# Attention scores in one-bank halves, one PSUM bank for weighing, three work banks, and a new order of steps

**Trace summary.** The page is one execution under the profiler, slowest core; times in us unless marked ns, Lnnn a source line. Parts: engine busy times, 40 slices in busy tenths (PEclk is TensorE's granted clock), DMA queues, the critical chain, the costliest instruction groups (busy, mean ns, idle before and its releaser), DMA issues.

```text
span 2492.2 us, 49538 instructions
## 1 busy us (share of the span) xinstructions
PE 2363.5 (95%) x18862; PEld 1745.2 (70%) x18862; DVE 1568.9 (63%) x2673; ACT 1120.0 (45%) x1761; POOL 517.7 (21%) x1120
## 2 busy tenths in 40 slices
PE   6999999999998999999999999999999999999976
PEld 4777777777776676777767677777777677777654
DVE  6757576666757657466675676666665757576422
ACT  3344445544444535435353544444453544545422
POOL 4211113222212222121113122111222212121100
PEclk9999999999999999999999999999999999999987
DMA  7412122321211132212111331121222312211100
GB/s 214 149 39 61 41 64 63 92 64 51 70 49 48 50 83 67 71 53 70 44 53 53 92 85 50 40 74 53 66 71 60 79 48 62 57 49 40 39 18 22
DMA packets 164233, 159.13 MB, mean 64 GB/s; under 512 B 17824, under 2 KB 162720, under 8 KB 162976
## 3 DMA queue, kind: packets, MB, share of 16 engines
q1 hardware_dynamic: 164000, 155.97, 22.9%
HBM read 35.71 MB, written 4.19 MB: 16 GB/s over the span
## 4 chain that ended last, share of the span: by engine, by line
PE 71%; issue 12%; DVE 8%; ACT 3%; DVEq 2%; POOL 2%; POOLq 1%; SPq 1%; DMA 1%; ACTq 0%
PE work L1078 17%; PE work L1069 13%; PE unit L1139 8%; PE out L1161 7%; PE unit L1111 7%; PE unit L1107 5%; PE unit L1135 4%; DVE neg_max L954 4%; PE work L1060 3%; PE work L1276 2%; ACT probs L739 1%; PE unit L1131 1%; PE work L1306 1%; DVE hidden_t L974 1%; DVEq L873 1%
## 5 line engine op out<-in xcount | busy, mean ns | idle before, releaser
L954 DVE TENSOR_REDUCE neg_max<-unit 128x4 f32<-128x1024 f32 (+1 forms) x640 | 727.2, 1163 | 286.6 <-PE unit L1111 281.5
L739 ACT ACTIVATE probs<-unit 128x1024 f32<-128x1024 f32 (+1 forms) x640 | 606.8, 980 | 474.1 <-PE unit L1139 471.2
L1078 PE MATMUL work<-par,hidden_t 128*128 128x256 f32 x1792 | 416.8, 382 | 5.3 <-ACT hidden_t L694 2.2
L1111 PE MATMUL unit<-key_stack,query_stack 96*128 96x256 bf16 x2048 | 350.8, 276 | 23.1 <-issue 8.2
L1078 PEld LDWEIGHTS work<-par,hidden_t 128*128 128x128 f32 x1792 | 332.1, 190 | 55.3 <-ACT hidden_t L694 4.8
L1139 PE MATMUL unit<-query_stack,key_stack 99*128 99x256 bf16 x2048 | 345.7, 276 | 11.0 <-ACT probs L739 4.3
L1069 PE MATMUL work<-tok_t,par 128*128 128x256 f32 x1408 | 335.6, 386 | 3.0 <-ACT tok_t L694 1.9
L1111 PEld LDWEIGHTS unit<-key_stack,query_stack 96*128 96x128 bf16 x2048 | 191.9, 99 | 142.4 <-DVE neg_max L954 23.1
L1069 PEld LDWEIGHTS work<-tok_t,par 128*128 128x128 f32 x1408 | 260.8, 193 | 40.8 <-ACT tok_t L694 4.5
L1161 PE MATMUL out<-probs,values 128*17 128x256 f32 x4096 | 269.2, 386 | 1.2 <-ACT probs L739 1.1
L1139 PEld LDWEIGHTS unit<-query_stack,key_stack 99*128 99x128 bf16 x2048 | 192.5, 98 | 73.9 <-ACT probs L739 14.6
(11 more groups left out here) (163 smaller groups left out, 3293.7 us busy)
## 6 DMA issues: line engine op xcount, KB each, us to landing
query_stack<-query_pieces SPq DMA_DIRECT2D x480, 128.0 KB, 2.4
key_stack<-key_pieces SPq DMA_DIRECT2D x384, 128.0 KB, 2.4
tok_t<-in_x_features SPq DMA_DIRECT2D x16, 256.0 KB, 2.7
c_in<-in_ctx SPq DMA_DIRECT2D x16, 256.0 KB, 3.0
ctx_t<-in_ctx_features SPq DMA_DIRECT2D x16, 256.0 KB, 3.0
x_in<-in_x SPq DMA_DIRECT2D x16, 256.0 KB, 3.2
m_in<-in_mask_self SPq DMA_DIRECT2D x16, 256.0 KB, 3.1
m_in<-in_mask_cross SPq DMA_DIRECT2D x16, 256.0 KB, 3.1
```

Of the source, the lines that this page charges most:

```text
L739: a_.activation(probs[:, n % PROB_BUFS, :, :, 0:width(l)], bank[:, :, :, 0:width(l)], ACT.Exp, scale=SCALE[l]).then_inc(exped, 1)
L954: v.tensor_reduce(neg_max[:, n % HALVES, :, 2 * (u % 4):2 * (u % 4) + 2], bank[:, :, :, 0:width(l)], AX.X, ALU.max, negate=True).then_inc( ...
L1078: last = pe.matmul(bank[:, t, :], src[:, t * P:(t + 1) * P], weight, start=(n == 0), stop=(n == len(parts) - 1))
L1111: last = pe.matmul(bank[:, t, i, 0:n], queries[0:ROWS, h, t * P:(t + 1) * P], keys[0:ROWS, 0 if l == "l2" else h, columns(l, t)], start=ma ...
```

**Old kernel.**

- time, median of 3: 2492.68 us (2490.92 to 2495.97)
- profiled execution, time: 2494.33 us
- its span: 2492.2 us
- TensorE busy: 2363.5 us, 95%
- VectorE busy: 1568.9 us, 63%
- ScalarE busy: 1120.0 us, 45%
- GpSimd busy: 517.7 us, 21%
- mean granted TensorE clock: 0.983

**Computes.**

```python
q = heads(x_q @ wq + bq); k = heads(x_kv @ wk + bk); v = heads(x_kv @ wv + bv)
scores = jnp.einsum('bqhd,bkhd->bhqk', q, k) * scale
attn = jax.nn.softmax(scores, axis=-1)
out = jnp.einsum('bhqk,bkhd->bqhd', attn, v).reshape(B, S, 256)
return residual + out @ wo + bo
```

**Modification.** A score unit was one tile of two banks, filled, read and released as a whole. Now each of its halves (`t` in the `max` steps, `k` in the `exp` steps) is a bank of its own with its own semaphore of being filled, and is reduced or exponentiated by its own instruction; there are four such banks instead of two pairs. `maxed` and `exped` count halves. The weighed values have one bank instead of two, shared by `out0` and `out1` of all batches, and the bank freed is a third work bank. `weigh` waits for the first halves of its probabilities before its first products and for the second halves before its second ones. `ORDER`, `CHAIN`, `BESIDE` and `SETUP_STEPS` are changed as well.

```diff
-UNIT_BUFS = 2
+UNIT_BUFS = 4
 PROB_BUFS = 4
-WORK = 2
+OUTS = 1
+WORK = 3
...
-    "l1.exp3 l1.weigh0 l1.exp4 l1.exp5 l1.weigh1 l1.exp7 l1.exp6 l1.weigh2 l1.out0 l1.weigh3 l1.out1 l1.mix0 "
...
+    "l1.exp2 l1.weigh0 l1.exp4 l1.exp5 l1.weigh1 l1.out0 l1.exp7 l1.exp6 l1.weigh2 l1.weigh3 l1.out1 l1.mix1 "
...
-        unit_psum = [ps(f"unit{i}", [P, T, 2, S]) for i in range(UNIT_BUFS)]
-        out_psum = [ps(f"out{a}", [P, 2, S]) for a in range(2)]
+        unit_psum = [ps(f"unit{i}", [P, 2, S]) for i in range(UNIT_BUFS)]
+        out_psum = [ps(f"out{a}", [P, 2, S]) for a in range(OUTS)]
         work_psum = [ps(f"work{i}", [P, 2, S]) for i in range(WORK)]
...
-        def wait_free_unit(pe, key):
-
-            n = UNIT_NO.place[key] % UNIT_BUFS
-            before = UNIT_NO.earlier(key, UNIT_BUFS)
-            if before and before[2][:3] == "max":
-                pe.wait_ge(maxed, MAX_NO.upto(before))
-            elif before:
-                pe.wait_ge(exped, EXP_NO.upto(before))
-            return unit_psum[n], unit_filled[n]
...
+        def wait_free_unit(pe, key, half):
+
+            n = T * UNIT_NO.place[key] + half
+            if n >= UNIT_BUFS:
+                before, part = UNIT_NO.keys[(n - UNIT_BUFS) // T], (n - UNIT_BUFS) % T
+                if before[2][:3] == "max":
+                    pe.wait_ge(maxed, T * MAX_NO.place[before] + part + 1)
+                else:
+                    pe.wait_ge(exped, T * EXP_NO.place[before] + part + 1)
+            return unit_psum[n % UNIT_BUFS], unit_filled[n % UNIT_BUFS]
...
-                        a_.activation(probs[:, n % PROB_BUFS, :, :, 0:width(l)], bank[:, :, :, 0:width(l)], ACT.Exp,
-                                      scale=SCALE[l]).then_inc(exped, 1)
+                        for k in range(T):
+                            bank = wait_full_unit(act, key, k)
+                            a_.activation(probs[:, n % PROB_BUFS, k, :, 0:width(l)], bank[:, :, 0:width(l)], ACT.Exp,
+                                          scale=SCALE[l]).then_inc(exped, 1)
...
-                        a_.copy(out_t(b, l)[:, 0:2, :], out_psum[0][:]).then_inc(out_taken, 1)
+                        a_.copy(out_t(b, l)[:, 0:2, :], out_psum[OUT_NO.place[key] % OUTS][:]).then_inc(out_taken, 1)
...
-                        v.tensor_reduce(neg_max[:, n % HALVES, :, 2 * (u % 4):2 * (u % 4) + 2], bank[:, :, :, 0:width(l)],
-                                        AX.X, ALU.max, negate=True).then_inc(maxed, 1)
+                        for t in range(T):
+                            bank = wait_full_unit(dve, key, t)
+                            v.tensor_reduce(neg_max[:, n % HALVES, t, 2 * (u % 4):2 * (u % 4) + 2], bank[:, :, 0:width(l)],
+                                            AX.X, ALU.max, negate=True).then_inc(maxed, 1)
...
-                    before = OUT_NO.earlier((b, l, f"out{g // 2}"), 2)
+                    before = OUT_NO.earlier(out, OUTS)
                     if before:
                         pe.wait_ge(out_taken, OUT_NO.upto(before))
-                pe.wait_ge(exped, max(EXP_NO.upto((b, l, f"exp{2 * g + k}")) for k in range(2)))
                 for k in range(T):
+                    pe.wait_ge(exped, max(T * EXP_NO.place[b, l, f"exp{2 * g + i}"] + k + 1 for i in range(2)))
```

More of the change, by code:

```diff
@@ L84 @@
 CHAIN = (
[3 rows of a table removed]
-    "self.values self.mix1 self.mix0 self.outT self.proj self.ln self.lnb self.lnT cross.q cross.qsplit cross.max0 "
[14 rows of a table removed]
[3 rows of a table added]
+    "self.values self.mix0 self.mix1 self.outT self.proj self.ln self.lnb self.lnT cross.q cross.qsplit cross.max0 "
[14 rows of a table added]
 )
 BESIDE = (
-    "self.loadc self.loadct self.loadx self.loadm self.inputs self.loadm2 self.ctxln l2.keys l2.ksplit self.negc "
+    "self.loadc self.loadct self.loadx self.loadm self.inputs self.ctxln self.loadm2 l2.keys l2.ksplit self.negc "
     "self.ctxlnb self.ctxnT cross.ksplit l1.keys l1.ksplit l3.keys l3.ksplit "
@@ L119 @@
 SETUP_STEPS = (
-    "par0 par1 fold wo_self par4 wo_cross columns_l1 par5 par6 turn_wo par8 par7 row_l2 par3 columns_l3 par2 row_l1 "
-    "row_l3 turn_bo bg wg "
+    "par0 par1 fold wo_self wo_cross par5 columns_l1 turn_wo par4 par6 row_l2 par7 par8 columns_l3 row_l1 row_l3 "
+    "turn_bo par3 par2 bg wg "
 ).split()
 ORDER = (
-    "0AAAAss0As00AA1AAABsBABss00A000B21000B10001ss0B000B0B11B0s010B00sBA010001010sB0C0111010C110s111C01s0"
-    "C1200ss11s11210C0112000s0101s000s10210C1021022101B000102002122012000C102C2C202022202110C122201001101"
@@ L126 @@
[L126 to L155, removed]
@@ L156 @@
-    "fdeffddefddfddfdfddfeefddffdOeOdddddeddeffedfdfdefffdfffefdeffdffffdfddffffffeffedffeefdfffedfeefeef"
-    "fffeeefeefeddffefePPefeeffeedffPffffffffefPfffeefeffeffffefffffeffefeffeeffeefefffffffffffeffeffffff"
-    "fffffffffffdfffffffffffffefffffffffffffffffffffffffffffffffff"
+    "0ssAAA1A0As00s1sAABAsB0000A100BA000B01s0020BA00s00B011s0A010011A100001000s1110s10111s0110s120C10B10C"
+    "s1B11101B101111B0CC2020100100s0C0s0001Cs00220C01022210B020220B00B202010212220220s2222010100s11020101"
@@ new lines @@
+    "011102211220CCC2001111DA1102A1101110021211s111Cs1001C211012210200C11121D00022001001210B0010000001212"
+    "221B022200102202202222101222110121221121012122112211102120211121112011120100120100022102002021020020"
+    "10020C10000020C0110D11010211210110110201A1112201120A11111120220211122201202202B22B212E22D22201022001"
+    "00022102000210200022010000001210012202222010202212212220222220220210222210211D01201110112031DD121132"
+    "231D311D1201331131321323311133123C231C3333E1223131333333113D3E221322311E2E3214DE322241340F242D23232E"
@@ new lines @@
+    "DE222243222242F344E2242FEE4444E44332244444E2444244421434424432443343244343322423F3435343233333433343"
+    "434433534434F443F5FF53F444333444355344345453555F53435453454334425534553DF54D355534535454555554453G45"
+    "34353F353554443533F3554333344E3533343543553545E43535334355F5FG55355534554345535554554453554443543445"
+    "434544455345333535544445434443334454333543553433454E333G5333353E354444444444453433444445454444444454"
+    "4543554554445453354455453H355554D44555335D5355544354343554444545444343443433443334443344434543343343"
@@ new lines @@
+    "34543G433353353334453345535455333544G75GH3GG35GG3535354H665H65H5563755G55575H5765565HH656H66576F6676"
+    "F5766756676766675666655677H766677575673I75H65H4777776H7775777577765755577675557575756G55655G56555575"
+    "5777755757775765767777I757I7557776757666I57776667I5666575658766786787685666666667H66H876886677677666"
+    "877866886877I665678787J768876887888867868688G77G768688677878887III87I7I6876776I678I77677787776866686"
+    "67876677666GG67867688876888676688668678788886688878768787877877678877868877777877668867I87I878778776"
@@ new lines @@
+    "6867668766867J66886767887687666867686H8677H666676666886786878878688886J888878886K7688868776887767776"
+    "78687778877778876766776786776667676678786687666676666787668666876868786786876687868886JJ666899879I98"
+    "88KI888J8888988a8998a98998989896889J6998JJ98998aJ89JK99999J99889889Ka8898K898898988aa98aa9888898898a"
+    "7a98a8a9aK88a8a9a8a8aaaJK8aaLa888aaKa89K9888aL89bK9aaL99a9Lbb9Kba99L899a9ab9Kb89K9bba9b99bLbLab999aM"
+    "Lb99La9b99ab9ba9abb9bL9bb9bL99aabb9aaba99aaaab9ab9a9bb9a9aaa9JbaaaJaababaaaaa9baa99aaabaLabba99aab9a"
@@ new lines @@
+    "9a99b99L9bb9a9a99K99bb99a9999a9bbKba999bbab9bababbbbbb99bb9abbbb9abbbab9bbaa9a9ab9bbbbaL99bL999bbaaa"
+    "ba9b9aaba9aabaaaabaaJabbJab9b9ab9aa99999KK9999999bab99bba999babbb9abbM9ab9b9bbabbbab9abbb99bbbaa9baa"
+    "ba9abab9aa9aaabaaaaabaaaa9aaa9ba9ab9bN9a9b99aM99a99bba99L9999Mbbba999b9a9babbb9b9aL9bbb9bab9aa9bb9bb"
+    "bbbbb99ab9abb9aa9aaabMM9aa9acbacabacbMNacb9abMabcccaMaaaabNacacbaacaaccacbacbMccccacccNMccbMcc9cacab"
+    "MccbcacccbabcbabcaccNbabbNcNNcbcbNbabbccbbabccbbbcdbNccNbcbbccdbcbbdcdccccbMbcbcdccdccOcbbdcMccdcdOO"
@@ new lines @@
+    "cdbdcbcccbbOcdecdOdccccdeddceddccecbdcddddedeeeOecdecdeeddcOeeedOdOededecedcNcdceedeeeccNeeeOdceeece"
+    "OcdeedcbdeccOccceecccdcccecddedcdedddddccdecdddcddcdOddddddcddedddceedcededdeeedcdNceeeNdeecccdecddc"
+    "ccceddcecdeeeeedeeccdeeecdcecceddceccecccccececdcdcecdeddcecdcdcedcedePMcMcdcecdPedddcOecddededOdddd"
+    "deccceccddedddccccdccdcececceceeeccccceecdcececceeecceeeddeceeeeececddcddeededcdececddecedddecefefPd"
+    "cdddeedPddPdddPeddddeedddefefedPeeddfePedPeeefdeeNfdNeeedeeefedcefeffedPffdfdffffPfefefffPdffdPffdff"
@@ L159 @@
+    "fdefffddefdddfddfefdedfddffedOOdddeddeddfdefffeddffffffefffffffefdfffffffdfffeefeffdfefdefeefdfffedd"
+    "effdffddfdPeePfeeffeedeffeefefffefeeffeffeefffefPdffPfffffefefffeffefeffeeffeeefffffeffffffeffffffff"
+    "ffffffffffeffffffffffffffffffffffffffffffffffffffffffffffffff"
 )
@@ L392, in scaled, with wait_full_unit @@
             return quarter(b, l, 0)
-        def wait_free_unit(pe, key):
-            n = UNIT_NO.place[key] % UNIT_BUFS
-            before = UNIT_NO.earlier(key, UNIT_BUFS)
```

(54 more changed lines are left out.)

**Forecast.** The prediction took TensorE to bound the kernel, busy for 2363.5 of 2492.2 us. It summed 2492.7 less 40 won plus 15 for the single output bank to about 2468 us, range 2436 to 2504.

**After the run.** The edit saved 2.2% of the run time.

The kernel after takes 2438.94 us (median of 4, 2436.91 to 2439.71) against 2492.39 us for the kernel before: a ratio of 0.9782 with a 95% interval of 0.9765 to 0.9799, or 53 us less. Its profiled span is 2436.6 us, 55.6 us shorter.

The account below looks back on a forecast made before the run.

Parts of the forecast that it names:

- Waits for score units: TensorE's waits behind reductions and exponentials: 7.4 us behind neg_max, 4.3 behind probs, with other such lines perhaps 25 us.
- The third work bank: On TensorE, transposes and dense products run ahead of slow consumers, giving another 10 to 20 us.
- The single bank for weighing: On TensorE's path, weigh2 waits for the copy of out0 and batches can't overlap; charged only 15 us.
- Hidden drains: Pipeline drains each short TensorE stop hides inside busy, priced by no row; 30 us at best returned, with drains perhaps 45.
- Added instructions: 640 more reductions and 640 more exponentials: 125 us more on ScalarE, some 60 on VectorE, both off the path.
- The forecast other side: 160 weighing rounds each leave TensorE 0.3 us short: 48 us lost against 30 won, near 2510 us; slower 0.21.

**Why the prediction was right in direction and wrong in size.**

I forecast 2468 us with a range of 2436 to 2504; measured were 2439 us. The way was right, the gain was 53 us and not 25. The forecast was a sum: 25 us from refilling score buffers sooner, 10 to 20 from a third work bank, some more from hidden pipeline drains, together taken as 40; less 15 lost to the single bank for weighing. The sum itself is not clean: 25 and 10 to 20 make 35 to 45 before any drains, not "some 30".

**The main cause.** With the score units cut into one-bank halves and nothing else changed the kernel took 2472.6 us, 20 us less than before. The other 33 us come with the third work bank, the single bank for weighing and the new order made for them, taken together. The order gives nothing on the old buffers: with ten steps moved forward so that it runs there, it took 2762.2 us, 270 us more than before. With the halves but two work banks and one for weighing it took 2643.1 us; with the third work bank on top 2453.8 us. In the old order a third work bank changed the time by about 5 us (2653.8 to 2648.9, both with one score buffer fewer, whose lack may mask part of its worth). Undoing only the halves in the kernel after cost 116 us (2554.7 us). Not run, and so open: whether an order made anew for two work banks, or the old order with only its copies moved, would have won part of the 33 us.

**Waits for score units: right in the old order.** I put the visible waits behind reductions and exponentials at 25 us. The rows of the kernel before add up to 24.2 us, and 7.8 are left with halves alone, which brought 20 us. That the same halves are worth 116 us under the new order was in no term.

**The third work bank: the step that failed.** I gave it "another 10 to 20 us", as a bank that lets products run ahead in whatever order there is, and then took 15 away for the bank that weighing gives up. So all that lies beyond the halves was forecast at about nothing, and it measured 33 us. The bank pays by what order it allows. Bank count alone sets the mean number of TensorE's steps between filling a work bank and filling it again: 4.4 with two banks and 7.0 with three, in either order. What the orders differ in is how often they leave a single step between with two banks: 93 times in the old order, 174 times in the new one. With three banks neither ever has fewer than two. So the new order puts steps that need a work bank closer together, and with two banks that cost 189 us. The waits for work banks of the weight loader, the part of TensorE's work that runs ahead of its matmuls, fell from 138 to 109 us, while halves alone left them at 143.

**The single bank for weighing: charged 15 us, hardly seen.** In the trace after TensorE waits once, 1.1 us, for the copy that frees this bank. With two work banks, taking the second bank for weighing away moved the time from 2637.4 to 2643.1 us; by the intervals that is between nothing and about 18 us, so 15 is not excluded under that order. And to keep within one bank the new order puts weighings side by side: its weighings form 204 runs on TensorE, not 267. A run of two is shorter than two of one, as the chain of waits of the kernel after shows (start, us, what):

```profile
1006.63 1.85 PE out L1166 x32
...
1091.78 0.99 PE out L1166 x16
```

Twice 0.99 less 1.85 is 0.13 us; times 63 runs that is 8 us, an estimate of my own from these rows. The busy time of these matmuls fell by 13.6 us (269.2 to 255.6), where halves alone left it at 268.3. No run isolates it.

**Hidden drains: sized at 15, measured 28.** Busy time of TensorE fell by 28.4 of the 55.6 us, for the same matmuls. The 13.6 us of the weighings are a part that comes of the order and not of a wait for a buffer; halves alone took 9.0 us off. The waits of the weight loader would have shown that there are many such stops, 860 against 171 in TensorE's own view, though not what they cost: their sum fell by 75 us, 60 of them in rows that name no releaser.

**Added instructions: harmless as forecast, but smaller.** I forecast 125 us more on ScalarE and 60 on VectorE; measured were 36 and 37. The forecast added up the lengths of single instructions. These are a whole exponential and reduction of the kernel before, then two halves of each of the kernel after (start, length, what):

```profile
1032.61 1.02 ACT L739 ACTIVATE probs<-unit 128x1024 f32<-128x1024 f32 x1 [4.90 <-PE unit L1139]
...
1599.69 1.19 DVE L954 TENSOR_REDUCE neg_max<-unit 128x4 f32<-128x1024 f32 x1
```

```profile
1084.67 1.09 ACT L741 ACTIVATE probs<-unit 128x512 f32<-128x512 f32 x2
...
1086.95 1.27 DVE L957 TENSOR_REDUCE neg_max<-unit 128x2 f32<-128x512 f32 x2
```

Two half exponentials behind each other take 1.09 us, not twice 0.59, because the second begins before the first has ended. The Trainium skill, ScalarE: Activation LUTs, section "What ACT_TABLE_LOAD costs", says that an activation with immediate scale and bias takes 186 ns and 0.833 ns per element, and that back-to-back ones overlap by some 93 ns. By that page's figures, as an estimate, halves of 512 would take 613 ns each and a pair about 1.13 us; the trace agrees within 0.05 us.

**The forecast other side did not come.** It had TensorE fall 0.3 us short behind the copy of the weighed values in each of 160 rounds, 48 us in all; the trace has one such wait of 1.1 us. What does cost that much is another kind of bank missing under an order that counts on it: 116 us with whole score units, 189 us with two work banks.

**What to carry to other kernels.**

In this kernel a buffer freed was worth about 5 us in the order at hand and 189 us in one that counts on it, and the new order cost 3 to 11% on buffers it was not made for. So price buffers and order as one thing, and test them by undoing parts under each order, not by adding up single effects. When an engine reads 95% busy, count its stops also in the queue that feeds it (here the weight loads), since each stop hides its pipeline tail inside "busy"; but don't take the sum of that queue's waits for the price. Cutting a buffer in halves lets the consumer start on the first half and the producer refill it while the second is read; no run here tells the two apart.

**What the runs showed of the hardware that I had not expected.**

- Splitting a PSUM reader costs far less than a single instruction's length says: two 512-element exponentials in 1.08 to 1.09 us against 1.02 for one of 1024; two reductions in 1.27 us against 1.19. The means of the profile's page (586 against 980 ns) mislead here, as they count the overlap twice: 1280 times 586 ns would be 750 us, and the group is busy for 643.5.
- One PSUM bank of eight was worth 181 us (the fourth score buffer in the old order) or 189 us (the third work bank in the moved one), and about 5 us elsewhere, which the intervals hardly tell from nothing (a third work bank in the old order with three score buffers, a second bank for weighing in the moved one). The moved order is the new one with ten steps moved forward.
- Four score matmuls show 0.61 us of busy time and two 0.39, so 0.11 us each and 0.17 us of tail. The Trainium skill, TensorE: Matmul & The Clock Gate, section "Single matmul latency", has for a single bf16 matmul a constant of about 166 ns beside the streaming time at the full clock; the 0.17 us here agree.
